# The square part of a folded two-layer product as seven half products, with a recut first load, in an f32 kernel on one core

## The chip, the core and the metric

The kernel runs on one core of one Trainium2 chip. The metric is the time that the device gives for one execution, in microseconds (us). Its engines are named as the profile names them: PE (TensorE, matrix products; PEld is its weight load), DVE (VectorE), ACT (ScalarE), POOL (GpSimd), and SP, which here only issues DMAs.

## The reference

Two layers run one after the other on x, 8 x 128 tokens of 512 numbers in f32. Each layer has a dense weight and a mixture of 8 low-rank experts of which 2 are chosen per token. Cut to what matters:

```python
def layer(x, W, Wr, A, B, bias_or_language):       # once with cond_*, once with ffn_*
    base = x @ W.T                                  # 512 x 512
    logits = x @ Wr.T                               # 8 experts; the first layer adds 5.0 to the language's
    gates = softmax_of_top_2(logits)
    h = einsum('btd,erd->bter', x, A)               # 8 experts x rank 16 = 128 columns
    return base + 2.0 * einsum('bter,bte,eor->bto', h, gates, B)   # the second layer adds b_base

out = x + layer2(layer1(x))
```

## The kernel before, in words

The dense parts of both layers and the residual are one 512 x 512 matrix C = W1·W2 + I, which the kernel makes first ("folding", `c_summed`), 128 rows (a block b) at a time, together with 136 more columns for the second layer's router and A, and 136 for the first layer's. A fifth block (b = 4) gives the first layer's B times the second layer's weights. Every f32 operand is split into a high part and a low part (`_hi`, `_lo`, type f32r); each product then takes three matmuls (high·high, high·low, low·high), which `passes` lists. ACT makes the high parts, DVE the low ones.

PE then runs, in this order, all written out by hand in its program: 30 warm-up matmuls on zeros; the folding (L461), whose first chunk of 128 inner rows comes in two pieces for each operand; eight *narrow* products of 272 columns, one per token tile (`x_product`, `narrow_summed`), from which ACT copies the results (L250); the *base* products x·C, 512 columns each (`base(t)`, L520, bank `wide_banks[t % 4]`), of tiles 0 to 2; the turn (transposition) of the gated h of layer one (`turn(0, q)`, L554), which DVE's first routing has to have made; base 3; the *second* products (L559, 256 columns, eight tiles), which give the last columns of the second layer from layer one; base 4 to 7, under which DVE runs the second routing; `turn(1, q)`; and the low-rank products of both layers (`from_hg1`, `from_hg2`, L559) for tiles 4 to 7 and then 0 to 3.

There are no pools and no scheduler: each engine runs its own list, and counts semaphores (`wait_ge`) against the others. PE, ACT and DVE take their lists strictly in order here, so a wait holds whatever stands behind it. What the change touches or its steps need: `m_split` and `s_low` (DVE, first loads), `c_high` (ACT) and `c_low` (DVE), which split a block of C out of PSUM, `route`, `gated`, `hgt_low` (DVE), `base_out` (DVE, L395, base plus bias to `sums`), `bias_put` (ACT, L256), and the last adds (L439, L443), from which SP stores.

The PE line of the square part is only this:

```python
mm = x_product(ps[:, wide_banks[t % STAY], :], t, 0, D, more=(t >= STAY))
```

which is 4 inner chunks x 3 passes = 12 matmuls of 512 columns for each of 8 tiles.

## Time and profile before

| what | value |
|---|---|
| time, median of 2 runs | 76.45 us (76.04 to 76.86) |
| the profiled execution's own time | 76.11 us |
| its span, first to last instruction | 74.3 us |
| mean granted TensorE clock in it | 1.000 |
| PE busy | 70.7 us (95%), 436 matmuls |
| PEld busy | 64.9 us (87%) |
| DVE busy | 42.7 us (57%), 110 instructions |
| ACT busy | 20.3 us (27%), 38 instructions |
| POOL busy | 0.9 us (1%), 7 instructions |
| chain that ended last | PE 95%, DVE 1% of the span |

The span stops 1.8 us short of the execution's own time, and the rest lies outside of what the trace holds. A row of the chain gives start, length, and what ran or was waited for. A row of the timeline adds, in brackets, how long the engine had stood idle before and what ended that.

### The profile page before, as it was taken

What the parts mean: (1) busy time and instruction counts of PE and PEld (TensorE: products, weight loads), DVE (VectorE), ACT (ScalarE), POOL (GpSimd) and SP (SyncE); (2) the same over time, 40 slices, a digit from 0 to 9 for tenths busy, and PEclk for the clock granted to TensorE, in tenths of its full rate; (3) what the DMA queues carried; (4) which work ended last, traced back from release to release, by engine and by line L of the source; (5) the groups of instructions that cost most, each with busy time, mean ns of one, the idle gap of its engine ahead of it and who ended that gap; (6) DMA issues with size and microseconds to landing.
All of it is one profiled execution on the core that took longest, in us unless ns stands there. A gap on an engine that the chain in (4) does not pass through costs nothing.

```text
span 74.3 us, 1105 instructions
## 1 busy us (share of the span) xinstructions
PE 70.7 (95%) x436; PEld 64.9 (87%) x436; DVE 42.7 (57%) x110; ACT 20.3 (27%) x38; POOL 0.9 (1%) x7
## 2 busy tenths in 40 slices
PE   4999999999999999999999999999999999999950
PEld 4979999999999999999888888998888889888950
DVE  0089899976579910000889019979893006296470
ACT  1532258244599332223910041001000005000000
POOL 4000000000000000000000000000000000000000
DMA  0999999971000000000000000000000000039565
GB/s 4 287 349 342 413 413 425 414 273 67 4 0 0 0 0 0 9 0 0 0 0 4 0 0 0 0 9 0 0 0 0 0 0 0 0 126 380 200 241 182
DMA packets 3604, 7.70 MB, mean 104 GB/s; under 512 B 528, under 2 KB 1296, under 8 KB 3600
## 3 DMA queue, kind: packets, MB, share of 16 engines
q1 hardware_dynamic: 3312, 7.31, 26.5%
q10 hardware_dynamic: 288, 0.33, 1.4%
q8 instruction: 3, 0.05, 0.3%
q14 instruction: 1, 0.01, 0.0%
HBM read 5.54 MB, written 2.10 MB: 103 GB/s over the span
## 4 chain that ended last, share of the span: by engine, by line
PE 95%; DVE 1%; issue 0%
PE ps L520 46%; PE ps L461 25%; PE ps L559 17%; PE ps L450 5%; PE ps L554 2%; DVE x_f L443 1%; DVE zeros L269 0%
## 5 line engine op out<-in xcount | busy, mean ns | idle before, releaser
L520 PE MATMUL ps<-r_hi,x_hi 128*128 128x272 f32 (+1 forms) x64 | 21.9, 343 | 0.0
L520 PE MATMUL ps<-r_hi,x_lo 128*128 128x272 f32 (+1 forms) x64 | 21.9, 342 | 0.0
L520 PE MATMUL ps<-r_lo,x_hi 128*128 128x272 f32 (+1 forms) x64 | 21.9, 342 | 0.0
L520 PEld LDWEIGHTS ps<-r_hi,x_lo 128*128 128x128 f32 x64 | 12.0, 188 | 1.4
L520 PEld LDWEIGHTS ps<-r_hi,x_hi 128*128 128x128 f32 x64 | 12.0, 188 | 1.3
L520 PEld LDWEIGHTS ps<-r_lo,x_hi 128*128 128x128 f32 x64 | 12.0, 188 | 1.3
L389 DVE TENSOR_TENSOR hgt_lo<-ps,hgt_hi 128x512 fp32r<-128x512 f32 x4 | 2.6, 686 | 8.9 <-ACT hgt_hi L264 8.9
L439 DVE TENSOR_TENSOR x_f<-ps,x_f 128x512 f32<-128x512 f32 x7 | 4.7, 691 | 3.1 <-PE ps L559 3.1
L264 ACT CAST hgt_hi<-ps 128x512 fp32r<-128x512 f32 x4 | 2.1, 590 | 16.0 <-PE ps L554 16.0
L400 DVE SCALAR_TENSOR_TENSOR logits<-is_lang,narrow 128x64 f32<-128x64 f32 x1 | 0.2, 227 | 9.0 <-ACT narrow L250 9.0
L250 ACT COPY narrow<-ps 128x272 f32<-128x272 f32 x8 | 3.1, 386 | 7.9 <-PE ps L520 7.9
L559 PE MATMUL ps<-bm_hi,hgt_hi 128*128 128x256 f32 (+2 forms) x17 | 5.2, 307 | 0.0
L559 PE MATMUL ps<-bm_lo,hgt_hi 128*128 128x256 f32 (+2 forms) x17 | 5.2, 304 | 0.0
L559 PE MATMUL ps<-bm_hi,hgt_lo 128*128 128x256 f32 (+2 forms) x17 | 5.2, 304 | 0.0
L461 PE MATMUL ps<-wm_hi 128*128 128x384 f32 (+1 forms) x24 | 4.9, 327 | 0.0
L298 DVE TENSOR_TENSOR x_lo<-x_f,x_hi 128x1024 fp32r<-128x1024 f32 x4 | 4.7, 1222 | 0.4 <-ACT x_hi L228 0.3
L314 DVE TENSOR_TENSOR r_lo<-ps,r_hi 128x384 fp32r<-128x384 f32 (+1 forms) x8 | 3.6, 490 | 2.2 <-ACT r_hi L237 2.2
L461 PE MATMUL ps<-wm_hi,wm_lo 128*128 128x384 f32 (+1 forms) x24 | 4.5, 311 | 0.0
L461 PE MATMUL ps<-wm_lo,wm_hi 128*128 128x384 f32 (+1 forms) x24 | 4.5, 311 | 0.0
L450 PE MATMUL ps<-zeros 128*128 128x128 bf16 x30 | 3.4, 313 | 1.0 <-DVE zeros L269 1.0
L237 ACT CAST r_hi<-ps 128x384 fp32r<-128x384 f32 (+1 forms) x8 | 3.0, 433 | 4.3 <-DVE ps L309 4.3
L461 PEld LDWEIGHTS ps<-wm_hi 128*128 128x128 f32 x24 | 3.9, 199 | 0.4 <-DVE wm_hi L273 0.3
(68 smaller groups left out, 100.3 us busy)
## 6 DMA issues: line engine op xcount, KB each, us to landing
x_f<-xt SPq DMA_DIRECT2D x4, 512.0 KB, 9.8
out<-x_f SPq DMA_DIRECT2D x7, 256.0 KB, 2.1
wm_f<-wm SPq DMA_DIRECT2D x3, 516.0 KB, 6.0
late_f<-s_late SPq DMA_DIRECT2D x1, 512.0 KB, 7.6
ar_f<-ar SPq DMA_DIRECT2D x1, 272.0 KB, 8.6
bias_all<-bias SPq DMA_DIRECT2D x1, 256.0 KB, 11.9
b_f<-b SPq DMA_DIRECT2D x1, 256.0 KB, 12.0
out<-x_f SPq DMA_DIRECT2D x2, 128.0 KB, 1.9
```

The lines of the kernel that those rows point to most:

```text
L237: nc.scalar.copy(dst, ps[:, bank, 0:hi - lo]).then_inc(c_hi_done, 1)
L250: nc.scalar.copy(narrow[:, t, :], ps[:, narrow_banks[t % 2], 0:PAIR]).then_inc(narrow_copied, 1)
L264: nc.scalar.copy(hgt_hi[n][:, q * BANK:(q + 1) * BANK], ps[:, turned_banks[n][q], :]).then_inc(hgt_hi_done, 1)
L298: nc.vector.tensor_tensor(x_lo[:, g], x_f[:, g], x_hi[:, g].bitcast(F32), ALU.subtract).then_inc(x_lo_done, 1)
L314: nc.vector.tensor_tensor(low, ps[:, bank, 0:hi - lo], high.bitcast(F32), ALU.subtract).then_inc(c_lo_done, 1)
L389: nc.vector.tensor_tensor(hgt_lo[n][:, cols], ps[:, turned_banks[n][q], :], hgt_hi[n][:, cols].bitcast(F32), ALU.subtract).then_inc(hgt_lo ...
L439: nc.vector.tensor_tensor(sums[:, t, :], ps[:, wide_banks[t % STAY], :], sums[:, t, :], ALU.add).then_inc(tile_done, 1)
L450: nc.tensor.matmul(ps[:, 7, 0:P], zeros[:, :], zeros[:, :], start=True, stop=True)
L461: mm = nc.tensor.matmul(ps[:, block_banks[b][h], 0:hi - lo], s, m[:, k, S_EARLY + lo:S_EARLY + hi], start=first, stop=last)
L520: mm = nc.tensor.matmul(dst, x_part(x_lo if low_x else x_hi, t, k), (r_lo if low_r else r_hi)[:, k, a:b], start=(k == 0 and n == 0), stop= ...
L554: mm = nc.tensor.transpose(ps[:, turned_banks[n][q], at:at + P], hg[:, t, :], ident[:, :])
L559: mm = nc.tensor.matmul(dst, (hgt_lo if low_h else hgt_hi)[n][:, t * P:(t + 1) * P], low if low_m else high, start=(first and i == 0), sto ...
```

## The change

The square part x·C is cut into halves: tokens into two (tiles 0 to 3 and 4 to 7, "A0", "A1"), the inner 512 into two, C's columns into two. In place of the eight half-size block products it computes seven, on blocks and on sums and differences of blocks: S1 to S4 of x, T1 to T4 of C. The seven are `product(...)` calls of 128 x 256 outputs. They are added up in PSUM in running sums, from which ACT and DVE take copies between one product and the next (`p1_out`, `p6_added`, `p5_added`, `p7_copied`, `p4_added`).

Who makes the sums: POOL S1 and S2 (four adds of 512 columns), DVE S3, S4 (1,024 columns) and T1 to T4 (512 columns). ACT makes the high part of each, DVE the low part. ACT copies C out of PSUM unrounded as well (`c_f`, eight copies of 256 columns). The new tiles lie in the places of `wm_f`, `wm_hi`, `wm_lo` and `late_*`, which are read no more by then. The output tiles go 0 to 7 in order, with 7 in two halves.

Apart from that: the folding's two column groups are 256 and 392 wide, in place of 384 and 264; the first piece of the left operand is 128 columns in place of 256; the second chunk comes in two transfers, one from SP's queue and one from ACT's; the warm-up takes 27 matmuls on a constant that the preamble has written, in place of 30 on zeros that DVE sets.

```diff
...
-HALF_A = 3 * P
+HALF = D // 2
+HALF_A = HALF
...
-WARM_UP = 30
+WARM_UP = 27
...
-        S0_CUT = 2 * P
+        S0_CUT = P
...
+        S1, S2, S4, S3 = range(4)
+        T2, T1, T3, T4 = range(4)
+        T_READY = {T3: 1, T1: 2, T2: 3, T4: 4}
...
-            for k in range(1, KC):
+            a, b = wm1_cols[0]
+            sp.dma_start(wm_f[:, 1, a:b], wm[0, :, a:b]).then_inc(wm1_in[0], 16)
+            for k in range(2, KC):
                 sp.dma_start(wm_f[:, k, :], wm[k - 1]).then_inc(wm_in[k], 16)
...
+            pool.wait_ge(m_lo_done, m_pieces_to(KC - 1))
+            pool.wait_ge(s_lo_done, s_pieces_to(KC - 1))
...
+            for g in range(2):
+                nc.gpsimd.tensor_tensor(s_f[:, S1, g], x_block(1, 0)[:, g], x_block(1, 1)[:, g],
+                                        ALU.add).then_inc(s12_summed, 1)
+            for g in range(2):
...
+            pool.wait_ge(s12_summed, 2)
+            for g in range(2):
+                nc.gpsimd.tensor_tensor(s_f[:, S2, g], s_f[:, S1, g], x_block(0, 0)[:, g],
+                                        ALU.subtract).then_inc(s12_summed, 1)
...
+            a, b = wm1_cols[1]
+            act.dma_start(wm_f[:, 1, a:b], wm[0, :, a:b]).then_inc(wm1_in[1], 16)
...
+                    if b < KC:
+                        a = D if lo and b < 2 else lo
+                        nc.scalar.copy(c_f[:, b, lo:lo + HALF], ps[:, bank, 0:HALF]).then_inc(c_copied, 1)
+                        nc.scalar.copy(r_hi[:, b, a:hi], ps[:, bank, a - lo:hi - lo]).then_inc(c_hi_done, 1)
...
+            act.wait_ge(c_summed, BLOCKS)
+            narrow_out(0)
+            narrow_out(1)
+            s_high(S1)
+            s_high(S2)
+            narrow_out(2)
+            t_high(T2)
+            t_high(T1)
+            narrow_out(3)
...
+            narrow_out(4)
+            narrow_out(5)
+            s_high(S4)
+            narrow_out(6)
+            narrow_out(7)
...
+            act.wait_ge(t_summed, 4)
+            p1_out(0)
+            p1_out(1)
+            exp(0)
+            p1_out(2)
+            p1_out(3)
+            s_high(S3)
+            t_high(T3)
...
+            for h, (a, b) in enumerate(m0_cols):
+                dve.wait_ge(wm1_in[h], 16)
+                m_split(1, a, b, h + 3)
+            s_low(1, 0, S_EARLY, s_pieces_to(1))
...
+            for b in range(EARLY):
+                c_diagonal(b)
...
+            dve.wait_ge(c_copied, 2 * KC)
+            b00, b01, b10, b11 = (c_f[:, 2 * i:2 * i + 2, l * HALF:(l + 1) * HALF] for i in range(2) for l in range(2))
+            nc.vector.tensor_tensor(t_f[:, T3], b11, b01, ALU.subtract).then_inc(t_summed, 1)
+            nc.vector.tensor_tensor(t_f[:, T1], b01, b00, ALU.subtract).then_inc(t_summed, 1)
+            dve.wait_ge(t_summed, 1)
+            nc.vector.tensor_tensor(t_f[:, T2], t_f[:, T3], b00, ALU.add).then_inc(t_summed, 1)
+
...
+            s_split_low(S1)
+            s_split_low(S2)
+            t_split_low(T2)
+            t_split_low(T1)
+            dve.wait_ge(s12_summed, 4)
+            nc.vector.tensor_tensor(s_f[:, S4], x_block(0, 1), s_f[:, S2], ALU.subtract).then_inc(s_summed, 1)
+            nc.vector.tensor_tensor(s_f[:, S3], x_block(0, 0), x_block(1, 0), ALU.subtract).then_inc(s_summed, 1)
+            dve.wait_ge(t_summed, 3)
+            nc.vector.tensor_tensor(t_f[:, T4], b10, t_f[:, T2], ALU.subtract).then_inc(t_summed, 1)
...
+            s_split_low(S4)
             dve.wait_ge(bias_in, 16)
-            dve.wait_ge(x_lo_done, GROUPS)
-            base_out(0)
+            dve.wait_ge(s_summed, 2)
+            for t in range(STAY):
+                dve.wait_ge(p6_summed, t + 1)
+                nc.vector.tensor_tensor(c10[:, t], ps[:, wide_banks[t], HALF:], bias_all[:, 0:HALF],
+                                        ALU.add).then_inc(p6_added, 1)
+            s_split_low(S3)
...
+            second_out(0)
+            t_split_low(T3)
+            second_out(1)
+            t_split_low(T4)
...
             route(1)
             gated(1, 0)
...
+            for n in (0, 1):
+                late_out(n)
...
+            nc.vector.tensor_tensor(c11, c11, p7_kept, ALU.add).then_inc(sums_step, 1)
...
+            for z in range(2):
+                dve.wait_ge(p4_summed, z + 1)
+                mine = c10[:, 2 * z:2 * z + 2]
+                nc.vector.tensor_tensor(mine, ps[:, z_banks[z], :].rearrange("p (t c) -> p t c", t=2), mine,
+                                        ALU.add).then_inc(p4_added, 1)
...
-            pe.wait_ge(zeros_set, 1)
             for _ in range(WARM_UP):
-                nc.tensor.matmul(ps[:, 7, 0:P], zeros[:, :], zeros[:, :], start=True, stop=True)
+                nc.tensor.matmul(ps[:, 7, 0:P], ones, ones, start=True, stop=True)
...
-            def base(t):
-                if t < 4:
-                    pe.wait_ge(c_lo_done, 2 * KC)
-                else:
-                    pe.wait_ge(base_copied, t - 3)
-                mm = x_product(ps[:, wide_banks[t % STAY], :], t, 0, D, more=(t >= STAY))
-                if t < STAY:
-                    mm.then_inc(base_summed, 1)
+            def product(dst, t, left, right, clears):
+
+                for c in range(2):
+                    for n, (low_x, low_r) in enumerate(passes):
+                        mm = nc.tensor.matmul(dst, left(low_x, t, c), right(low_r, c),
+                                              start=(clears and c == 0 and n == 0), stop=(c == 1 and n == 2),
+                                              skip_group_check=True)
+                return mm
...
-                    pe.wait_ge(late_added, 2)
+                    pe.wait_ge(late_added, 4)
...
-            for t in range(STAY - 1):
-                base(t)
+            pe.wait_ge(c_lo_done, 2 * KC)
+            for t in range(STAY):
+                product(right_half(t), t, a_block(0, 0), b_block(0, 0), True).then_inc(p1_summed, 1)
+            for t in range(STAY):
+                pe.wait_ge(p1_copied, t + 1)
+                product(left_half(t), t, a_block(0, 1), b_block(1, 0), False)
+            pe.wait_ge(sx_lo_done, S2 + 1)
+            pe.wait_ge(t_lo_done, T2 + 1)
+            for t in range(STAY):
+                product(right_half(t), t, s_block(S2), t_block(T2), False).then_inc(p6_summed, 1)
             turn(0, 0)
             turn(0, 1)
-            base(STAY - 1)
+            pe.wait_ge(sx_lo_done, S1 + 1)
+            pe.wait_ge(t_lo_done, T1 + 1)
+            for t in range(STAY):
+                pe.wait_ge(p6_added, t + 1)
+                product(right_half(t), t, s_block(S1), t_block(T1), False).then_inc(p5_summed, 1)
...
-            for t in range(STAY, TILES):
-                base(t)
+            pe.wait_ge(sx_lo_done, S4 + 1)
+            for t in range(STAY):
+                pe.wait_ge(p5_added, t + 1)
+                product(right_half(t), t, s_block(S4), b_block(1, 1), False)
+            pe.wait_ge(sx_lo_done, S3 + 1)
+            pe.wait_ge(t_lo_done, T3 + 1)
+            pe.wait_ge(late_added, 2)
+            for t in range(STAY):
+                mm = product(z_half(t), t, s_block(S3), t_block(T3), t % 2 == 0)
+                if t % 2:
+                    mm.then_inc(p7_summed, 1)
+            pe.wait_ge(t_lo_done, T4 + 1)
+            for t in range(STAY):
+                if t % 2 == 0:
+                    pe.wait_ge(p7_copied, t // 2 + 1)
+                mm = product(z_half(t), t, a_block(1, 1), t_block(T4), False)
+                if t % 2:
+                    mm.then_inc(p4_summed, 1)
             turn(1, 0)
             turn(1, 1)
...
-            for t in range(STAY - 1):
-                pe.wait_ge(tile_done, t + 1)
+            for t in range(STAY, LAST):
+                pe.wait_ge(hgt_lo_done, 4)
+                pe.wait_ge(tile_done, t - STAY + 1)
                 from_hg2(t, True, False)
...
```

Names in the instruction orders below: `wm_f`, `wm_hi`, `wm_lo` of 1,024 columns are S, its high and low part; `t_f`, `t_hi`, `t_lo` the same of T. ACT, while PE runs the narrow products (L250 before, L319 now):

```order
L237 CAST bm_hi<-ps 128x264
L250 COPY narrow<-ps 128x272 [waits narrow_summed] x8
L252 CAST b_hi<-b_f 128x512 [waits b2_in]
L256 COPY x_f<-bias_all 128x4x392 [waits x_lo_done,bias_in]
L261 ACTIVATE exps<-below_max 128x64 [waits below_max_done]
```

```order
L319 COPY narrow<-ps 128x272 [waits narrow_summed]
L326 CAST wm_hi<-wm_f 128x1024 [waits s12_summed] x2
L319 COPY narrow<-ps 128x272 [waits narrow_summed]
L330 CAST t_hi<-t_f 128x512 [waits t_summed] x2
L319 COPY narrow<-ps 128x272 [waits narrow_summed]
L342 CAST b_hi<-b_f 128x512 [waits b2_in]
L319 COPY narrow<-ps 128x272 [waits narrow_summed] x2
L326 CAST wm_hi<-wm_f 128x1024 [waits s_summed]
L319 COPY narrow<-ps 128x272 [waits narrow_summed] x2
```

Casts that wait for POOL and DVE now stand between the narrow copies, two of them ahead of the copy of tile 2. DVE, from the first gated h (L380 before, L532 now) to the second routing (L422, L592):

```order
L380 TENSOR_TENSOR hg<-narrow,gates 128x512
L395 TENSOR_TENSOR x_f<-ps,bias_all 128x512 [waits base_summed,x_lo_done,bias_in]
L389 TENSOR_TENSOR hgt_lo<-ps,hgt_hi 128x512 [waits hgt_hi_done] x2
L395 TENSOR_TENSOR x_f<-ps,bias_all 128x512 [waits base_summed] x3
L411 TENSOR_TENSOR b_lo<-b_f,b_hi 128x512 [waits b2_hi_done]
L420 TENSOR_TENSOR narrow<-ps,narrow 128x2x136 [waits second_summed] x4
L422 COPY logits<-narrow 128x64 [waits second_added]
```

```order
L532 TENSOR_TENSOR late_f<-narrow,gates 128x512
L462 TENSOR_TENSOR wm_lo<-wm_f,wm_hi 128x1024 [waits sx_hi_done]
L566 TENSOR_TENSOR x_f<-ps,bias_all 128x256 [waits p6_summed,s_summed,bias_in]
L566 TENSOR_TENSOR x_f<-ps,bias_all 128x256 [waits p6_summed] x3
L462 TENSOR_TENSOR wm_lo<-wm_f,wm_hi 128x1024 [waits sx_hi_done]
L541 TENSOR_TENSOR hgt_lo<-ps,hgt_hi 128x512 [waits hgt_hi_done] x2
L572 TENSOR_TENSOR x_f<-ps,bias_all 128x256 [waits p5_summed] x4
L580 TENSOR_TENSOR narrow<-ps,narrow 128x2x136 [waits second_summed]
L467 TENSOR_TENSOR t_lo<-t_f,t_hi 128x512 [waits t_hi_done]
```

The low part of the turned h (`hgt_lo`), which the second products need, now stands behind four adds that wait for the sixth product and behind a split of 1,024 columns.

## Rows read from the trace of the kernel before

**Rows 1.** The chain of waits in order of time: start, length, what.

```profile
0.99 3.38 PE ps L450 x30
4.40 18.37 PE ps L461 x120
22.77 20.48 PE ps L520 x132
43.25 0.87 PE ps L554 x8
46.92 2.83 PE ps L559 x24
49.74 11.13 PE ps L520 x48
...
61.74 10.00 PE ps L559 x54
```

**Rows 2.** DMA issues of the first chunk: KB each, us from issue to landing.

```profile
wm_f<-m ACTq DMA_DIRECT2D x1, 192.0 KB, 3.2
...
wm_f<-s SPq DMA_DIRECT2D x1, 128.0 KB, 3.0
```

**Rows 3.** Timeline of the first chunk on PE, then DVE: start, length, merged.

```profile
4.40 1.43 PE L461 MATMUL ps<-wm_hi 128*128 128x384 f32 x6
5.67 1.05 PE L461 MATMUL ps<-wm_lo,wm_hi 128*128 128x384 f32 x6
...
7.46 0.34 PE L461 MATMUL ps<-wm_hi 128*128 128x384 f32 x1
...
3.99 0.36 DVE L273 CAST wm_hi<-wm_f 128x384 fp32r<-128x384 f32 x1 [3.06 <-DMA wm_f<-m]
4.85 0.29 DVE L273 CAST wm_hi<-wm_f 128x264 fp32r<-128x264 f32 x1
5.18 0.43 DVE L275 TENSOR_TENSOR wm_lo<-wm_f,wm_hi 128x264 fp32r<-128x264 f32 x1
```

**Rows 4.** Timeline of ACT: narrow copies, 1,024-column casts, first turn.

```profile
21.70 2.01 ACT L228 CAST x_hi<-x_f 128x1024 fp32r<-128x1024 f32 x2
25.84 0.39 ACT L250 COPY narrow<-ps 128x272 f32<-128x272 f32 x1 [1.13 <-PE ps L520]
28.87 0.39 ACT L250 COPY narrow<-ps 128x272 f32<-128x272 f32 x1 [1.13 <-PE ps L520]
43.72 1.07 ACT L264 CAST hgt_hi<-ps 128x512 fp32r<-128x512 f32 x2 [6.34 <-PE ps L554]
```

**Rows 5.** Timeline of DVE, from the last x splits to the end.

```profile
21.84 3.50 DVE L298 TENSOR_TENSOR x_lo<-x_f,x_hi 128x1024 fp32r<-128x1024 f32 x3 [0.33 <-ACT x_hi L228]
26.16 0.22 DVE L342 TENSOR_TENSOR is_lang<-expert,ids_all 128x64 f32<-128x64 int32 x1
35.42 0.23 DVE L400 SCALAR_TENSOR_TENSOR logits<-is_lang,narrow 128x64 f32<-128x64 f32 x1 [9.03 <-ACT narrow L250]
39.09 1.29 DVE L380 TENSOR_TENSOR hg<-narrow,gates 128x512 f32<-128x512 f32 x2
44.34 1.29 DVE L389 TENSOR_TENSOR hgt_lo<-ps,hgt_hi 128x512 fp32r<-128x512 f32 x2 [3.37 <-ACT hgt_hi L264]
49.78 0.44 DVE L420 TENSOR_TENSOR narrow<-ps,narrow 128x272 f32<-128x272 f32 x1 [0.27 <-PE ps L559]
53.89 1.29 DVE L380 TENSOR_TENSOR hg<-narrow,gates 128x512 f32<-128x512 f32 x2
55.74 0.71 DVE L431 TENSOR_TENSOR x_f<-ps,bias_all 128x240 f32<-128x240 f32 x2
```

**Rows 6.** The last piece of x: issue (duration ns, first and last start), then landing times.

```profile
L191 SPq DMA_DIRECT2D x_f<-xt x3: 448/486/738, 4.5 to 5.8; - x3
...
DMA to landing us min/median/max: 1.7/2.1/10.6
```

**Rows 7.** Timeline of POOL: its largest instruction.

```profile
1.13 0.29 POOL L209 TENSOR_SCALAR_AFFINE_SELECT ident<-ident 128x128 f32<-128x128 f32 x1
```

More of the change, by code:

```diff
@@ L390, in hgt_low, with bias_of, late_out @@
                                             hgt_hi[n][:, cols].bitcast(F32), ALU.subtract).then_inc(hgt_lo_done, 1)
-            def base_out(t):
-                dve.wait_ge(base_summed, t + 1)
-                nc.vector.tensor_tensor(sums[:, t, :], ps[:, wide_banks[t % STAY], :], bias_all[:, :],
-                                        ALU.add).then_inc(base_copied, 1)
+            halves = [sums[:, i * STAY:(i + 1) * STAY, l * HALF:(l + 1) * HALF] for i in range(2) for l in range(2)]
+            c00, c10, c11 = halves[0], halves[2], halves[3]
+            def bias_of(l):
+                return bias_all[:, l * HALF:(l + 1) * HALF].unsqueeze(1).to_broadcast([P, STAY, HALF])
+            def late_out(n):
+                tiles = slice(n * PER_SECOND, (n + 1) * PER_SECOND)
+                part = ps[:, second_banks[n], :].rearrange("p (t c) -> p t c", c=AHEAD)
+                nc.vector.tensor_tensor(sums[:, tiles, LATE:], part[:, :, 0:D - LATE], sums[:, tiles, LATE:],
+                                        ALU.add).then_inc(late_added, 1)
             dve.wait_ge(narrow_copied, TILES)
@@ L424, in _ @@
             gated(1, 0)
-            dve.wait_ge(base_copied, STAY)
-            for n in range(TILES // PER_SECOND):
-                tiles = slice(n * PER_SECOND, (n + 1) * PER_SECOND)
-                part = ps[:, second_banks[n], :].rearrange("p (t c) -> p t c", c=AHEAD)
-                on = (sums[:, tiles, LATE:] if n * PER_SECOND < STAY else
-                      bias_all[:, LATE:].unsqueeze(1).to_broadcast([P, PER_SECOND, D - LATE]))
-                nc.vector.tensor_tensor(sums[:, tiles, LATE:], part[:, :, 0:D - LATE], on,
-                                        ALU.add).then_inc(late_added, 1)
+            dve.wait_ge(bias_put, 1)
@@ L433, in _ @@
+            for n in (0, 1):
+                late_out(n)
+            dve.wait_ge(b2_hi_done, 1)
+            nc.vector.tensor_tensor(b2_lo[:, :], b2_f[:, :], b2_hi[:, :].bitcast(F32),
+                                    ALU.subtract).then_inc(b2_lo_done, 1)
+            dve.wait_ge(p1_copied, STAY)
+            nc.vector.tensor_tensor(c00, p1_kept, bias_of(0), ALU.add).then_inc(sums_step, 1)
             hgt_low(1)
-            dve.wait_ge(bias_put, 1)
             dve.wait_ge(late_added, TILES // PER_SECOND)
-            for n, t in enumerate(lora_order):
-                dve.wait_ge(lora_summed, n + 1)
+            dve.wait_ge(p7_copied, 2)
@@ L512, in x_part, with x_product @@
                 return part[:, g, k, at:at + P]
[L514 removed]
+            def x_product(dst, t, a, b):
                 for k in range(KC):
@@ L521, in x_product @@
                                               (r_lo if low_r else r_hi)[:, k, a:b],
-                                              start=(k == 0 and n == 0), stop=(not more and k == KC - 1 and n == 2))
+                                              start=(k == 0 and n == 0), stop=(k == KC - 1 and n == 2))
                 return mm
```

246 lines of the change are left out of this document (171 added, 75 removed).

## The prediction

> **What bounds the kernel now.** I read the chain of waits first [rows 1]. It is PE from the first warm-up to the last matmul, with no helper in between: each row begins where the one before it ends. So a shorter PE program shortens the kernel, microsecond for microsecond, as long as no helper takes PE's place. Then I read the timelines of ACT and DVE [rows 4, 5] for the brackets: how long each had been idle, and what ended that. DVE waits 9.03 us for the narrow copies, ACT 6.34 us for the turn; these are the gaps into which new work can go. Last the first chunk [rows 2, 3], the only stage where PE depends on DMA.
>
> **The square part.** A base product is 12 matmuls of 512 columns. Four tiles, 48 matmuls, take 11.13 us [rows 1], 0.232 each, 2.78 a tile; eight tiles take 22.26. One of the seven new products is four tiles x 2 inner chunks x 3 passes = 24 matmuls of 256 columns. The second products are exactly that, 24 of 256 columns, in 2.83 us [rows 1], 0.118 each. Seven take 19.81. **The gain is 22.26 - 19.81 = 2.45 us**, not the eighth (2.78) that the arithmetic promises, since a half-width matmul costs 51% of a full one. The low-rank products keep their number and widths, so the tail of 10.00 us stays. The turns stay too (0.87).
>
> **Who must keep up.** All times are on the clock of the trace of before.
>
> *POOL.* It cannot begin S1 before the last piece of x has landed: issued at 5.8, the longest landing 10.6 [rows 6], so 16.4. No two-input add of POOL stands in the trace. Its nearest row is a 128-column select in 0.29 us [rows 7]; four times the columns make 1.16, so four adds 4.6, done at 21.1. ACT wants S1 after the copy of narrow tile 1, at 25.84 + 0.39 = 26.2 [rows 4], and S2 at 27.2. The lower bound for an add is DVE's own rate, 3.50/3/2 = 0.58 for 512 columns [rows 5]; an upper one is worked out among the rivals. I take 1.16, of which nothing shows. The Trainium skill, GPSIMD Engine Reference, section 3.1, gives 4,497 ns for a two-input f32 add of 2,048 columns; by that page the estimate is 1.12 us an add and the sum is the same.
>
> *A rule that speaks against the change.* DVE's splits of x begin at 21.84 [rows 5], and have both inputs in SBUF; until then DVE mostly reads PSUM. The Trainium skill, SBUF — State Buffer, section Who interferes with whom, says that a DVE instruction with two SBUF inputs and a POOL instruction that reads SBUF block each other in full. By the times above POOL is done before those splits, so the rule would change nothing; it bites if POOL starts late or is slow.
>
> *C's blocks on ACT.* Eight copies of 256 columns come on top, some 0.3 us each, 2.5 in all; against that DVE now adds the first three diagonals at once, so ACT no longer waits for each. I expect ACT to reach the x casts at most 0.5 later than before. The narrow product of tile 2 needs x's next split only at about 25.6, and the earliest such split was under way at 21.84, so this is free.
>
> *ACT in the narrow products.* Tiles come every (28.87 - 25.84)/2 = 1.51 us. Behind the copy of tile 1 (26.2) ACT casts S1 and S2, 2.01 us together [rows 4], and copies tile 2 by 28.6. PE's tile 4 waits for that copy and would start at about 28.7, just before ACT was free to copy tile 3 (28.87). The slack is 0.1 us. Then two casts of 512 columns (1.07, the price of the two in the turn) and the copy of tile 3, done at 30.1, against PE's tile 5 at 30.2. Zero to 0.3 us of waiting here; I take 0.1.
>
> *DVE before the first routing.* From 26.2, where is_lang now ends [rows 5], it has four operations of 1,024 columns and six of 512: 7 x 1.17 = 8.2 us, up to 34.6, before the logits, which start at 35.42 when the last narrow copy comes. It fits with 0.8 to spare. Even 2.5 us of delay would do no harm: the routing and gating end at 40.4, and PE's turn comes at 43.25, after products P1, P2 and P6 (8.49 us, where three bases took 8.35).
>
> *DVE between the turn and the second products.* P6 ends at about 43.3, so its last add is done at 43.9, the split of S3 at 45.1, and `hgt_low` (1.29) at 46.4. PE, which before needed that at 46.92, is covered by P5 (2.83 where base 3 was 2.80), to 46.9. Slack 0.5 us.
>
> *The second routing.* Four P5 adds, four narrow adds, two T splits and two late adds (0.4, 0.44, 0.6 and 0.35 each, by column count from rows 5; 5.3 in all, from 46.4) are done at about 51.6; the logits of before began right behind the narrow add of 49.78 + 0.44. Logits to the end of gating took 55.18 - 50.2 = 5.0 us [rows 5]; the two late adds that `turn(1)` now waits for as well cost 0.71. Ready: 57.3. PE's cover falls from four bases (11.13) to three products (8.49), so it arrives at 49.75 + 8.49 = 58.2. Slack 0.9 us, where it was 5.7.
>
> *The tail.* Two adds of 512 columns for P4 (0.7 each) stand between the output adds of tiles 3 and 4. DVE makes them while PE computes tiles 4 and 5; it catches up by tile 6. Free.
>
> **The first chunk.** The first DVE cast is of 256 columns for 384: 0.36 becomes at most 0.29. Its transfer is 128 KB for 192 KB, 3.0 us for 3.2 [rows 2]. PE can start 0.27 earlier, at 4.13. But the other piece grows to 392 columns: its cast (0.36) stands behind the split of the first (0.43, at 4.45 at the earliest), and its transfer has 64 KB more, some 0.2 us, which puts the high part at 4.8 to 5.05. Behind it stand the remaining matmuls of the chunk. Twelve take 7.46 - 5.67 = 1.79 [rows 3], so the chunk's eighteen take 2.69, less the three of 256 columns (0.35): 2.33. The chunk ends at 7.2 to 7.45, where it ended at 7.46. The gain is 0 to 0.25; I take 0.1. Shorter warm-up and no wait for zeros move nothing by themselves: PE waits for data at 4.40 either way. The second chunk's two transfers carry the same bytes; its products follow the first's without a gap now, so an earlier arrival finds PE busy.
>
> **The sum**, against the profiled execution's 76.11 (span 74.3 and 1.8 around it): 76.11 - 2.45 - 0.1 + 0.1 = 73.66. **I forecast 73.7 us.** The median of the two runs is 76.45, so this is 3.6% under it, 3.2% under the profiled one. About 2% of a median, 1.5 us here, is what a measurement can tell from no change: below 74.9 counts as faster, above 78.0 as slower.
>
> **Rivals.** *A thin cover breaks.* Every slack above but the first routing's is 0.9 us or less and stands on durations added end to end. If DVE runs 1 to 1.5 us behind my account from the turn on (handoffs between ACT, DVE and PE that I put at nothing), PE waits 0.5 to 1 us ahead of the second products, and 0.1 to 0.6 ahead of `turn(1)`, of which the first wait gives most back: 74.2 to 75.1. For it: DVE's list grows by some twenty operations. Against it: the brackets show handoffs of a tenth or two.
>
> *The warm-up no longer carries PE to its high clock.* Thirty matmuls of 128 columns take 3.38 us, 0.113 each [rows 1]: that is the 1.2 GHz level, while 256 columns in 0.118 is the 2.4 GHz level. The granted clock, 1.000 for the whole span, does not show this change of level. The first six real matmuls took 1.27, the later six 0.9 each [rows 3], so the rise came among them. Now 27 end at about 3.8 and PE stands still until 4.13; before, the pause was 0.03. If that puts the rise off by the whole first chunk, it costs up to 2.69 more, 2.3 after what the chunk loses already: 76.0, no change. Against it: warm-up also begins some 0.2 earlier. The Trainium skill, TensorE: Matmul & The Clock Gate, Part 1, has the low level as the default that sustained activity releases; by that rule a short pause should matter little, and no row here shows a pause.
>
> *POOL is slow (the slower side).* ACT takes its list in order, so `narrow_out(2)` stands behind the cast of S2, and PE's narrow tile 4 behind that copy. With p the time of one add, S2 is there at 16.4 + 4p, PE goes on at 16.4 + 4p + 1.0 + 0.4, and waits whatever of that lies past 28.7. This passes the gain of 2.5 at p = 3.35 us, 2.9 times the row's rate. At p = 4.6 (four times the rate) PE loses 7.5: 78.7, slower than before. The DVE splits that it would then meet make it likelier, once p is over 1.4.
>
> **How the numbers follow.** My forecast, 0.75: by its own bounds 73.3 (a quarter us from the first chunk, no waits) to 74.3 (none from it, 0.5 of waits). Thin cover 0.13, half of it over 74.9. Clock 0.07. POOL 0.04. The rest, 0.01, is unknown. An execution can lie 0.4 off the median (76.04 to 76.86), which widens both ends. I give 73.0 to 75.1. Faster 0.81, same 0.15, slower 0.04.
>
> **What would show it.** The chain stays PE throughout; the products' line has 168 matmuls in about 19.8 us; the last matmul starts at about 69.0. POOL's adds last 1.2 and end near 21; the copy of narrow tile 2 ends near 28.6; `hgt_low` near 46.4; the second gating near 56.6. I am wrong if a DVE or ACT line stands in the chain with more than 0.5 us, if the 256-column products take more than 0.125 a matmul, or if the first chunk takes more than 3.1 us.

## The result, and the profile after

| | before | after |
|---|---|---|
| median | 76.82 us (76.04 to 77.04, 10 executions) | 74.71 us (74.16 to 75.56, 11 executions) |
| ratio, 95% interval | | 0.9739 (0.9693 to 0.9786) |
| the profiled execution | 76.11, span 74.3 | 75.70, span 73.8 |
| PE busy | 70.7 us, 436 matmuls | 70.1 us, 505 matmuls |
| DVE busy | 42.7 us | 57.8 us (78%) |
| ACT busy | 20.3 us | 29.8 us (40%) |
| POOL busy | 0.9 us | 6.0 us |

The changed kernel is faster by 2.6%, 2.1 us. The forecast was 73.7, a whole microsecond lower; the range (73.0 to 75.1) holds the median. A ratio compares only executions within 1.5% of the fastest of their kernel (six of twelve in e2, two of six in e5 and e11, four of ten in e10), while medians and ranges are given over all of them, since in some of the kernels below the higher executions are the finding. The profiled execution of after, which is not among its eleven, is longer than any of them.

The chain of waits of the kernel after, to set beside [rows 1] (start, length, what):

```profile
1.17 2.86 DMA wm_f<-s
4.03 0.02 issue
4.05 0.41 ACT wm_hi L284
4.47 0.04 issue
4.51 20.42 PE ps L645 x119
24.93 12.10 PE ps L712 x96
37.03 8.42 PE ps L732 x72
...
46.33 2.76 PE ps L732 x24
49.09 2.83 PE ps L772 x24
51.91 8.30 PE ps L732 x72
60.22 0.87 PE ps L767 x8
61.09 9.98 PE ps L772 x54
```

Read it in two parts. From the narrow products on, PE still follows PE without a gap, and the seven products take 8.42 + 2.76 + 8.30 = 19.48 us where the eight base tiles took 22.26. The gain is 2.78, the whole eighth. Ahead of the narrow products the chain is new: it comes in through a load and a cast of ACT, and the folding, which is the same arithmetic, takes 20.42 where it took 18.37. The narrow products start at 24.93; in [rows 1] the folding ended at 22.77. **This execution loses 2.2 us in the opening and gains 2.8 in the square.**

The opening on PE's timeline (start, length, merged matmuls; the last row is ACT's), to set beside [rows 3]:

```profile
0.77 3.04 PE L634 MATMUL ps<-const-bfloat16-1.0 128*128 128x128 bf16 x27 [0.77 <-PEq L888]
3.87 2.42 PE L645 MATMUL ps<-wm_hi 128*128 128x256 f32 x6
6.09 1.82 PE L645 MATMUL ps<-wm_lo,wm_hi 128*128 128x256 f32 x6
7.71 1.82 PE L645 MATMUL ps<-wm_hi,wm_lo 128*128 128x256 f32 x6
9.33 1.37 PE L645 MATMUL ps<-wm_hi 128*128 128x256 f32 x6
10.54 1.05 PE L645 MATMUL ps<-wm_lo,wm_hi 128*128 128x256 f32 x6
...
4.05 0.40 ACT L284 CAST wm_hi<-wm_f 128x256 fp32r<-128x256 f32 x1 [0.33 <-DMA wm_f<-s]
```

Six folding matmuls (three of 256 and three of 392 columns) follow each other after 0.88 us at the 2.4 GHz level, from 10.54 on, and after 1.62 at the 1.2 GHz level, from 6.09 to 9.33. In [rows 3] the twelve from 5.67 on already take 1.79, 0.9 for six. So PE runs some five microseconds longer at the low level. The granted clock reads 1.00 through all of it, as it did before.

The other rows that the prediction named (timelines of POOL, ACT, DVE):

```profile
16.55 2.55 POOL L266 TENSOR_TENSOR wm_f<-x_f 128x512 f32<-128x512 f32 x2 [15.12 <-DMA x_f<-xt]
19.27 2.54 POOL L272 TENSOR_TENSOR wm_f<-wm_f,x_f 128x512 f32<-128x512 f32 x2 [0.17 <-POOL wm_f L266]
...
30.17 0.39 ACT L319 COPY narrow<-ps 128x272 f32<-128x272 f32 x1
...
46.96 1.28 DVE L541 TENSOR_TENSOR hgt_lo<-ps,hgt_hi 128x512 fp32r<-128x512 f32 x2
...
56.70 1.29 DVE L532 TENSOR_TENSOR late_f<-narrow,gates 128x512 f32<-128x512 f32 x2
```

A POOL add takes 1.27 to 1.30 us. With the 2.2 us of the opening taken off, the copy of narrow tile 2 ends at 28.4 (forecast 28.6), `hgt_low` at 46.1 (46.4), the second gating at 55.8 (56.6). No helper stands in the chain after the first chunk but the last add.

### The profile page after: what moved, and what is told of

Same layout as the page of the kernel before. It is cut to its first block, busy times and chain, and to the rows that moved or that the text cites. A ratio compares the mean times of both kernels' runs of the same rounds, so it can differ in the third digit from the quotient of the medians.

```text
span 73.8 us, 1308 instructions
## 1 busy us (share of the span) xinstructions
PE 70.1 (95%) x505; PEld 68.6 (93%) x505; DVE 57.8 (78%) x133; ACT 29.8 (40%) x60; POOL 6.0 (8%) x11
## 4 chain that ended last, share of the span: by engine, by line
PE 90%; DMA 4%; DVE 1%; ACT 1%; SPq 1%; issue 0%
PE ps L645 28%; PE ps L732 26%; PE ps L772 17%; PE ps L712 16%; DMA wm_f<-s 4%; PE ps L767 2%; DVE x_f L628 1%; ACT wm_hi L284 1%; SPq L231 1%
## 5 line engine op out<-in xcount | busy, mean ns | idle before, releaser
L712 PE MATMUL ps<-r_hi,x_hi 128*128 128x272 f32 x32 | 9.3, 290 | 0.0
L712 PE MATMUL ps<-r_hi,x_lo 128*128 128x272 f32 x32 | 9.3, 289 | 0.0
L712 PE MATMUL ps<-r_lo,x_hi 128*128 128x272 f32 x32 | 9.2, 288 | 0.0
L732 PE MATMUL ps<-t_hi,wm_hi 128*128 128x256 f32 x24 | 6.7, 280 | 0.0
L732 PE MATMUL ps<-t_hi,wm_lo 128*128 128x256 f32 x24 | 6.6, 277 | 0.0
L732 PE MATMUL ps<-t_lo,wm_hi 128*128 128x256 f32 x24 | 6.6, 277 | 0.0
L645 PE MATMUL ps<-wm_hi 128*128 128x256 f32 (+1 forms) x24 | 6.1, 382 | 0.2
L712 PEld LDWEIGHTS ps<-r_lo,x_hi 128*128 128x128 f32 x32 | 6.0, 188 | 0.0
L712 PEld LDWEIGHTS ps<-r_hi,x_lo 128*128 128x128 f32 x32 | 6.0, 188 | 0.0
L712 PEld LDWEIGHTS ps<-r_hi,x_hi 128*128 128x128 f32 x32 | 6.0, 188 | 0.0
```

The lines of the kernel that those rows point to most:

```text
L645: mm = nc.tensor.matmul(ps[:, block_banks[b][h], 0:hi - lo], s, m[:, k, S_EARLY + lo:S_EARLY + hi], start=first, stop=last)
L712: mm = nc.tensor.matmul(dst, x_part(x_lo if low_x else x_hi, t, k), (r_lo if low_r else r_hi)[:, k, a:b], start=(k == 0 and n == 0), stop= ...
L732: mm = nc.tensor.matmul(dst, left(low_x, t, c), right(low_r, c), start=(clears and c == 0 and n == 0), stop=(c == 1 and n == 2), skip_grou ...
```

## The experiments

Theory: the square gives all that it promised, and the recut opening takes part of it back, by way of PE's clock level. Rivals: the opening is only this execution's bad luck; the loss comes from one of the cuts or from the second chunk's two transfers; the helpers slow the middle. All kernels in one table; "before" is the kernel before, run in between on the same chip, in 17 executions each time.

| | kernel | median, range (executions) | before | ratio, 95% |
|---|---|---|---|---|
| e1 | after, 34 warm-up matmuls | 74.43, 73.66 to 75.16 (6) | 76.57 | 0.9684 (0.9624 to 0.9744) |
| e2 | before, the new warm-up | 77.18, 75.98 to 78.42 (12) | 76.57 | 0.9983 (0.9938 to 1.0027) |
| e3 | after, left operand's first piece 256 | 74.56, 73.89 to 74.95 (6) | 76.57 | 0.9728 (0.9671 to 0.9785) |
| e4 | the square alone | 73.87, 73.5 to 74.09 (6) | 76.57 | 0.9643 (0.9594 to 0.9693) |
| e5 | after, one transfer for chunk two | 75.59, 74.35 to 76.22 (6) | 76.28 | 0.9782 (0.9698 to 0.9865) |
| e6 | e1, e3 and e5 together | 74.25, 73.58 to 74.67 (6) | 76.28 | 0.9695 (0.9636 to 0.9753) |
| e7 | e4 with 34 on the constant | 73.91, 73.51 to 74.1 (6) | 76.28 | 0.966 (0.9618 to 0.9703) |
| e8 | before, two transfers | 76.86, 76.2 to 77.13 (12) | 76.28 | 1.0048 (1.0013 to 1.0083) |
| e9 | e4, POOL's adds three times | 86.11, 85.51 to 86.73 (4) | 76.44 | 1.1252 (1.1189 to 1.1316) |
| e10 | e4, one DVE split three times | 77.19, 75.53 to 77.66 (10) | 76.44 | 0.998 (0.9925 to 1.0035) |
| e11 | e4 with 27 on the constant | 75.04, 73.54 to 75.31 (6) | 76.44 | 0.9656 (0.9586 to 0.9725) |
| e12 | e4 with two transfers | 74.07, 73.57 to 74.68 (6) | 76.44 | 0.9662 (0.962 to 0.9704) |

**e4, the square alone.** The seven products with every load and the warm-up as before (the column groups 256 and 392 stay, since C is cut there):

```diff
-WARM_UP = 27
+WARM_UP = 30
...
+            nc.vector.memset(zeros[:, :], 0.0).then_inc(zeros_set, 1)
...
-        S0_CUT = P
+        S0_CUT = 2 * P
-        m0_cols = tuple((S_EARLY + lo, S_EARLY + hi) for lo, hi in HALVES)
+        m0_cols = ((S_EARLY, S_EARLY + 3 * P), (S_EARLY + 3 * P, S_EARLY + M_COLS))
...
-            for k in range(2, KC):
+            for k in range(1, KC):
                 sp.dma_start(wm_f[:, k, :], wm[k - 1]).then_inc(wm_in[k], 16)
```

> The seven half products behind the loads and the warm-up of before (pieces of 384 and 264 and of 256 and 128 columns, second chunk in one transfer, 30 warm-ups on zeros). Both theories: the square gives its 2.8 us undiminished, 74.0, ratio 0.963. If the new front is worth something or costs nothing: 0.974 or above, as the changed kernel.

73.87 us, 2.70 under the kernel before, and no execution over 74.09. Its chain:

```profile
5.25 17.69 PE ps L640 x117
22.94 12.18 PE ps L707 x96
35.12 8.42 PE ps L727 x72
...
44.41 2.76 PE ps L727 x24
...
50.00 8.43 PE ps L727 x72
```

The narrow products start at 22.94 (before: 22.77), and the square's rows are those of the kernel after. So the square is worth its 2.7 us by itself and the opening of the change takes back 0.8 us of the median, by the ratios 0.0096 of 76.6, 0.7 us. The two intervals only touch, and the lowest execution of the kernel after (74.16) lies above the highest of e4, so chance is an unlikely reason.

**e1 to e3, single parts of the opening.** e1 and e3 undo one each in the changed kernel, e2 does one in the kernel before:

```diff
-WARM_UP = 27
+WARM_UP = 34
```

> Clock theory (the pause between the last warm-up and the first chunk's matmuls keeps TensorE at its lower level into the third chunk): 34 warm-ups reach to about 4.4, no pause is left, the first six matmuls take 1.3 and the next six 0.9 each as in the kernel before; time 0.6 to 1.0 us under the changed kernel, ratio to before about 0.963. Data theory (the first chunk is late because the second piece of its left operand, 256 columns, lands at 4.03): nothing changes, 0.974, or 0.1 us slower since three matmuls start later.

```diff
-WARM_UP = 30
+WARM_UP = 27
...
-                nc.tensor.matmul(ps[:, 7, 0:P], zeros[:, :], zeros[:, :], start=True, stop=True)
+                nc.tensor.matmul(ps[:, 7, 0:P], ones, ones, start=True, stop=True)
```

> The kernel before with the change's warm-up alone (27 on the constant). Clock theory: a pause of 0.7 us opens ahead of the first real matmul at 4.40, the rise comes later in many executions; 0.3 to 1.5 us slower than before, ratio 1.004 to 1.02. Data theory: the first matmul waits for its data either way, ratio 1.000.

```diff
-        S0_CUT = P
+        S0_CUT = 2 * P
```

> The changed kernel with the first piece of the left operand 256 columns wide again. Data theory: the second block's matmul no longer waits for a piece that lands at 4.03, the first chunk ends about 0.3 us earlier, ratio about 0.970. Clock theory: the standstill between 4.0 and 4.5 goes, the pause after the warm-up stays; between the changed kernel's 0.974 and 0.965, and the rise still late in some executions.

e2 tells most. Its twelve executions fall into two groups, six from 75.98 to 76.8 and six from 77.57 to 78.42; the kernel before has none above 77.05 in the seventeen beside it. The trace of e2 is that of an execution of the lower group (76.8); in it the high level comes at 6.7 us from the span's start, where it came at about 5.0 in [rows 3]. The upper group was not traced. e1 and e3 each give back little (their intervals hold the changed kernel's 0.9739). e1's timeline shows why one part is not enough:

```profile
3.98 0.36 PE L645 MATMUL ps<-wm_hi 128*128 128x256 f32 x1
4.95 1.04 PE L645 MATMUL ps<-wm_hi 128*128 128x256 f32 x5 [0.61 <-ACT wm_hi L284]
5.84 1.04 PE L645 MATMUL ps<-wm_lo,wm_hi 128*128 128x256 f32 x6
6.72 1.04 PE L645 MATMUL ps<-wm_hi,wm_lo 128*128 128x256 f32 x6
8.35 0.59 PE L645 MATMUL ps<-wm_hi 128*128 128x256 f32 x3 [0.59 <-ACT wm_hi L287]
```

Here the high level comes within the warm-up (its last matmuls follow each other after 0.06 us for 0.107), and PE now stands still for data: 0.61 us after a single matmul, for the second piece of the left operand, and 0.59 for the second chunk. With the high level early, the loads bind.

**e5, one transfer for the second chunk**, the rest as after:

```diff
-            a, b = wm1_cols[0]
-            sp.dma_start(wm_f[:, 1, a:b], wm[0, :, a:b]).then_inc(wm1_in[0], 16)
-            for k in range(2, KC):
+            for k in range(1, KC):
                 sp.dma_start(wm_f[:, k, :], wm[k - 1]).then_inc(wm_in[k], 16)
```

> The changed kernel with the second chunk in one transfer again, all else as changed. Transfer theory (two queues make the second chunk land at 6.8 and 7.6 instead of 5.7, since the third chunk's transfer now shares the engines with its second part): it lands at 5.7 again; 0.3 to 0.9 us faster than the changed kernel, most in the executions in which TensorE reaches its high level early; ratio to before about 0.967, fastest execution near 73.3. If the clock alone is to blame: as the changed kernel, 0.972.

It was not faster: 75.59, four of six above 75.5. In its trace the chunk landed no earlier than the two transfers do after (7.8 us from the span's start, against 6.8 and 7.6), and the low level lasted to some 8.5. So one transfer doesn't bring the chunk earlier by itself, and the split as such isn't shown to cost anything here.

**e6 and e7, all but the constant and the right operand's cut, and that cut too.** e6 is e1, e3 and e5 in one. e7 undoes the cut of the right operand's first piece as well, and so is e4 with the warm-up of e1 in place of its own:

```diff
-        m0_cols = tuple((S_EARLY + lo, S_EARLY + hi) for lo, hi in HALVES)
+        m0_cols = ((S_EARLY, S_EARLY + 3 * P), (S_EARLY + 3 * P, S_EARLY + M_COLS))
```

> The changed kernel with 34 warm-ups, the first left piece of 256 columns and the second chunk in one transfer; the cuts of 256 and 392 columns and the constant stay. If clock and transfer together make up the front's loss, they are both gone: 73.4 to 73.8, ratio 0.960 or less, spread of the executions under 0.7 us. If the cut of 256 and 392 costs by itself: above 73.9, as the square alone or worse.

> The seven half products with all loads as before, and 34 warm-ups on the preamble's constant in place of 30 on zeros. Clock theory: warm-up starts 0.2 earlier and has no pause; the high level comes at the latest as before, 73.5 to 73.8, ratio about 0.960, at most 0.3 better than with 30 on zeros (0.964). Transfer theory says nothing of it: 0.964.

74.25 and 73.91. What is left between them, 0.3 us, lies inside the intervals; e7 is e4 over again. So 34 matmuls on the constant are worth what 30 on the zeros are. e7's chain shows the one place where the helpers do bind, the narrow products: by way of DVE's splits of x and ACT's casts it comes to a copy that PE waits for:

```profile
21.95 4.41 DVE x_lo L409 x3
...
30.14 0.29 ACT narrow L314
...
30.48 4.80 PE ps L703 x36
```

PE's 96 narrow matmuls take 12.42 us here, 12.18 in e4 and 12.10 in the kernel after.

**e8 and e12, the two transfers alone**, in the kernel before and in e4:

```diff
-            for k in range(1, KC):
+            cut = S_EARLY + 2 * P
+            sp.dma_start(wm_f[:, 1, 0:cut], wm[0, :, 0:cut]).then_inc(wm_in[1], 16)
+            for k in range(2, KC):
...
+            act.dma_start(wm_f[:, 1, cut:], wm[0, :, cut:]).then_inc(wm1b_in, 16)
```

(e12 has the change's own lines, from `wm1_cols`.)

> The kernel before with the second chunk in two transfers, one from each queue, and nothing else (the split of the right operand waits for both). Transfer theory: the chunk lands at about 7.6 instead of 5.7, TensorE, which wants it at 7.46, stands still for 0.6 to 1.2 us: ratio 1.008 to 1.016. If two queues carry the same bytes as fast as one: 1.000.

> The kernel of e4 with the second chunk in two transfers, from SP's queue and from ACT's, cut and split as the change does it; the first chunk and the warm-up as before. If two transfers cost what they cost in the kernel before (e8: 0.35 us, second chunk's last byte at 7.0 in place of 5.7), 74.2 to 74.3. If they are free, as the prediction has it and as e5 would have it, 73.9. Where the chunk lands late, PE stands still ahead of it at about 6.7 to 7.2.

e8 is slower by 0.5% (0.1 to 0.8%), e12 within 0.2 us of e4. In e12's trace the two parts landed at 5.6 and 5.8, in e8's at 6.8 and 7.0, in that of the kernel after at 6.8 and 7.6, with the issues at 1.64 or 1.65 in all three. Over all fourteen traces it isn't the number of transfers that parts early from late: the chunk's last byte is there at 5.7 to 7.0 in the nine whose right operand is cut as before, and at 7.3 to 8.8 in the five with first pieces of 256 and 392 columns (after, e1, e3, e5 and e6). The new cut thus goes with a later second chunk, by one trace of each kernel; why it does, no run shows. e8's traced execution (77.04, 0.93 above the traced one of the kernel before) has no stand for the chunk: PE starts 0.11 later and its folding takes 19.14 us for 18.37, with the high level at about 6.9 in place of 5.0. What the two transfers themselves cost stays open between nothing and 0.6 us. In e1 and e3 PE does wait for the chunk (landed at 8.8 and 8.6), but these have the new cut too.

**e11, the warm-up alone in e4.** 27 matmuls on the constant; from e7 it differs in one number:

```diff
-WARM_UP = 34
+WARM_UP = 27
```

> The kernel of e4 with the changed warm-up alone: 27 matmuls on the constant for 30 on the zeros, loads as in the kernel before. With 34 on the constant (e7) it took 73.91. If what costs is the pause between the 27th matmul and the first data, as in e2, about half of the executions lie 1.5 to 2 us higher, near 75.5, and the others near 73.9. If e2's two clusters came of something else, all lie at 73.5 to 74.2.

75.04, four of six from 74.92 to 75.31 and the others at 73.54 and 74.25. e7 has no execution above 74.1. Their openings, e11 first:

```profile
0.77 3.04 PE L625 MATMUL ps<-const-bfloat16-1.0 128*128 128x128 bf16 x27 [0.77 <-PEq L879]
4.30 2.15 PE L636 MATMUL ps<-wm_hi 128*128 128x256 f32 x6 [0.48 <-DVE wm_hi L384]
6.24 1.82 PE L636 MATMUL ps<-wm_lo,wm_hi 128*128 128x256 f32 x6
7.86 1.52 PE L636 MATMUL ps<-wm_hi,wm_lo 128*128 128x256 f32 x6
9.22 1.06 PE L636 MATMUL ps<-wm_hi 128*128 128x256 f32 x6
```

```profile
0.77 3.56 PE L625 MATMUL ps<-const-bfloat16-1.0 128*128 128x128 bf16 x34 [0.77 <-PEq L879]
4.37 0.62 PE L636 MATMUL ps<-wm_hi 128*128 128x256 f32 x3
5.17 0.81 PE L636 MATMUL ps<-wm_hi 128*128 128x392 f32 x3 [0.18 <-DVE wm_hi L384]
5.81 1.04 PE L636 MATMUL ps<-wm_lo,wm_hi 128*128 128x256 f32 x6
```

The folding begins at the same time, 4.30 and 4.37. In e11 PE stood still for 0.48 us ahead of it, in e7 it did not; e11 then needs 4.92 us for its first eighteen matmuls, at the low level for most of them, and e7 is at the high level from 3.9 on, within the warm-up. Seven small matmuls, on data nobody reads, are worth 1.1 us of the median, by the four higher executions, of which one was traced. Whether it is the stand or the missing matmuls that put the rise off isn't shown, since the edit changes both.

The matmuls' start-to-start times date the rise in all fourteen traces, one execution each (us from the span's start):

| warm-up | the high level comes at |
|---|---|
| 34 on the constant | 3.6 (e1), 3.9 (e7), 6.7 (e6) |
| 30 on the zeros | 3.7 (e12), 4.0 (e4), 4.7 (e10), 5.0 (before), 6.2 (e9), 6.9 (e8) |
| 27 on the constant | 4.0 (e3), 6.7 (e2), 8.4 (e5), 8.9 (e11), 10.0 (after) |

It varies with every warm-up, and only with 27 does it come later than 7. So the warm-up is one part of the opening that costs. The loads are the other: where the high level comes early in spite of them, as in e1 and e3, PE stands for the left operand's second piece and for the second chunk. How the changed kernel's loss divides between the two, these runs don't say. With the same 27 the changed kernel's first data come 0.4 us earlier than e11's (3.87), and its median is 0.3 lower.

**e9, the third rival's price.** Each of POOL's four adds in e4 done three times:

```diff
             for g in range(2):
+                for n in range(2):
+                    nc.gpsimd.tensor_tensor(s_f[:, S1, g], x_block(1, 0)[:, g], x_block(1, 1)[:, g],
+                                            ALU.add).then_inc(pool_again, 1)
+                    pool.wait_ge(pool_again, 2 * g + n + 1)
                 nc.gpsimd.tensor_tensor(s_f[:, S1, g], x_block(1, 0)[:, g], x_block(1, 1)[:, g],
                                         ALU.add).then_inc(s12_summed, 1)
```

> The kernel of e4 (seven products, loads and warm-up of the kernel before: 73.87 us), with each of POOL's four adds done three times over; the results are the same. By the third rival of the prediction, ACT's list makes PE wait: the first add of e4 starts at 17.57 and one takes 1.27, so the twelfth ends at about 32.9; with the cast of S2 (1.0) and the copy of narrow tile 2 (0.39) PE goes on with its narrow tile 4 at about 34.3, where it went on at about 28.7. That is 5.5 us, and the time 79.4, slower than the kernel before (76.5). The rival to this: ACT's order binds nothing, because PE has other work or because the wait is given back later (DVE has its sums and splits done by then, and the first routing had 3 us to spare): less than 1 us, under 75.

86.11, 12.2 us over e4. The wait is where it was said to be, and is longer; behind it comes a cost that no theory had. Timelines of PE, POOL and DVE, and the granted clock in 40 slices of 2.1 us:

```profile
38.88 0.56 PE L716 MATMUL ps<-r_hi,x_hi 128*128 128x272 f32 x1 [9.52 <-ACT narrow L324]
39.24 0.43 PE L716 MATMUL ps<-r_lo,x_hi 128*128 128x272 f32 x1
...
23.57 2.15 POOL L269 TENSOR_TENSOR wm_f<-x_f 128x512 f32<-128x512 f32 x1
25.89 4.28 POOL L276 TENSOR_TENSOR wm_f<-wm_f,x_f 128x512 f32<-128x512 f32 x2 [0.17 <-POOL wm_f L269]
...
22.40 6.63 DVE L421 TENSOR_TENSOR x_lo<-x_f,x_hi 128x1024 fp32r<-128x1024 f32 x3 [0.38 <-ACT x_hi L298]
...
PEclk9999999999999999555569999999999999999999
```

First, the adds that meet DVE's splits take 2.15 and DVE's three splits 6.63, where alone they take 1.27 to 1.30 and 3.50 [rows 5]; the twelfth add ends at 37.4, and PE stands still for 9.52 us. With the time that each of the four then takes, (37.37 - 16.82)/4 = 5.14, the prediction's formula lets PE go on at 16.82 + 4 x 5.14 + 1.0 + 0.4 = 38.8; it went on at 38.88. Second, the clock falls during the stand, and PE goes on at the low level: the four narrow tiles that are left take 8.45 us, where four take 6.1 in e4 (12.18 for eight). That is 2.4 us more, and 9.5 + 2.4 is nearly all of the 12.2 that it lost.

**e10, the first rival's price.** DVE's split of S3, just ahead of `hgt_low`, three times over:

```diff
+            dve.wait_ge(sx_hi_done, S3 + 1)
+            for n in range(2):
+                nc.vector.tensor_tensor(sx_lo[:, S3], s_f[:, S3], sx_hi[:, S3].bitcast(F32),
+                                        ALU.subtract).then_inc(dve_again, 1)
+                dve.wait_ge(dve_again, n + 1)
             s_split_low(S3)
             hgt_low(0)
```

> The kernel of e4, with DVE's split of S3 (1.17 us, just ahead of the low part of the turned h) done three times over; the results are the same. By the account of the thin cover the 2.34 us go against a slack of 0.84 there in e4 (the low part of the turned h ends at 46.33, PE starts the second products at 47.17), and PE stands still 1.5 us ahead of them: 75.4. If PE has more cover than the trace says, or the delay is given back at the second turn, under 74.5. If the second routing's cover goes too, both waits add up, and it is over 76.

77.19, 3.3 over e4. Its chain, and the granted clock in 40 slices of 1.9 us:

```profile
46.30 1.23 DVE wm_lo L457
47.52 1.21 DVE hgt_lo L536 x2
48.73 0.14 issue
48.87 4.59 PE ps L773 x24
...
PEclk9999999999999999999999999955999999999999
```

DVE enters the chain, and PE stands still for 1.85 us ahead of the second products (1.5 expected). The 24 second products then take 4.59 where they take 2.83, 1.76 more, with the clock granted at a half. Six of ten executions lie from 77.16 to 77.66, with a mean granted clock of 0.977; the four others (75.53 to 76.66) are granted 1.000, without the fall. None of these four was traced, and three of them lie 0.7 to 0.9 us above what e4 and the stand add up to (75.7), which stays open.

## Why the prediction was right in its range and wrong in its middle

*The square.* Right in mechanism, too small by an eighth of its size: 2.45 forecast, 2.78 measured, 2.70 in the time of e4. The step that was mis-sized is "a half-width matmul costs 51% of a full one": it took 0.118 from the second products, and the products' 256 columns take 19.48/168 = 0.116, half of 0.232. The second products still take 2.83 in the kernel after, where the 24 matmuls of P5 take 2.76: the row taken for a model was the dearer one.

*The helpers.* As forecast. POOL's adds take 1.27 to 1.30 for 1.16. The slack ahead of the second products is 0.85 (0.5 forecast), that ahead of `turn(1)` 1.6 (0.9), and ACT's waits in the narrow products, put at 0 to 0.3, don't show in the kernel after (12.10 us for the 96 matmuls), and are 0.1 and 0.3 in e4 and e7. The rule that a DVE instruction with two SBUF inputs and a POOL instruction that reads SBUF block each other (the Trainium skill, SBUF — State Buffer, section Who interferes with whom) was said to change nothing, since POOL would be done before the splits of x. That holds in the traces of after and of e10, where POOL starts at 16.55 and 16.63: the splits take 3.50 us. The prediction's own condition, that it bites if POOL starts late, came true in those of e4, e12 and e7, where POOL waits for x about a microsecond longer and starts at 17.5 to 17.8. There the two meet; in e4:

```profile
20.29 2.56 POOL L270 TENSOR_TENSOR wm_f<-wm_f,x_f 128x512 f32<-128x512 f32 x2 [0.17 <-POOL wm_f L264]
...
22.02 4.17 DVE L412 TENSOR_TENSOR x_lo<-x_f,x_hi 128x1024 fp32r<-128x1024 f32 x3 [0.38 <-ACT x_hi L289]
```

The three splits take 4.17 for 3.50 [rows 5], 0.67 more for 0.83 us of overlap. In e7 they take 4.41 and stand in the chain, which is where its 0.3 us of waiting comes from. By that rule e9's longer adds and splits are to be expected, and its trace agrees in that both grow (2.15 and 6.63 us); that each blocks the other in full it doesn't show.

*The first chunk.* This step failed: "the gain is 0 to 0.25; I take 0.1". It cost 0.7 to 0.85 us of the median, and 2.2 in the profiled execution. Two statements in it were wrong. "Shorter warm-up and no wait for zeros move nothing by themselves: PE waits for data at 4.40 either way": e11 and e2 show that the data do come at about the same time (4.30 and 4.20) and that the high level comes later in the traced executions; that it does so in about half or more of all is read from their times. And the account followed only the right operand. The first piece of the left operand, 128 columns, serves block 0 alone; blocks 1 and 2 wait for the second, which landed at 4.03 and was cast by 4.45 (the head of the chain after). PE started at 3.87, earlier than the 4.13 forecast, and had to wait again after a single matmul, until 4.51 (the chain counts 119 of the 120 from there). The first chunk took from 3.87 to 9.33, 5.5 us, for the 3.1 beyond which the prediction called itself wrong. That an earlier second chunk would find PE busy holds in this trace, but only because of the low level: in e1 PE stands 0.59 us for it. (Two sums were a little off and change nothing: the chunk's end by its own terms is 4.8 to 5.05 plus 2.33, 7.1 to 7.4; and `is_lang` ends at 26.4 in [rows 5], where 26.2 is written.)

*The clock rival* is thus what happened, at a chance of 0.07 and in part: the price in a bad execution (2.05 us more for the folding) is near the 2.3 worked out, but not all executions pay it. The prediction set against it that no row showed a pause, and a page's rule by which a short one should matter little (the Trainium skill, TensorE: Matmul & The Clock Gate, Part 1: the low level is the default, which sustained activity releases). The rule itself stands in these traces, all of which begin at 0.107 us a warm-up matmul and rise later; the inference that the shorter warm-up is therefore harmless does not (e11). That the pause as such does it is not shown: in the kernel after, PE stood for only 0.06 us behind the 27th matmul (3.81 to 3.87) before its first real one, and has the latest rise of all, in e3 it stood for 0.17 and is at the high level from 4.0, and in e6 no pause follows the 34th and the low level still lasts to about 6.7. What sets whether an execution pays stays open.

*The other two rivals* did not come true. Where they were made to, the waits stood where they were said to stand: 1.85 us for 1.5 expected in e10, and 9.52 for 5.5 in e9, since each add took longer than alone; with the adds' real time the formula gives the moment. Both left out that PE falls to the low level after such a stand, which added 2.4 and 1.8 us in the traced executions.

The sum of the changes, then: where -2.45 - 0.1 + 0.1 stood, the runs say -2.8 for the square, +0.7 for the opening and nothing for the waits, -2.1 in all, which is the difference of the two medians. That is 0.35 of the missing microsecond. The other 0.7 is the base: the profiled execution's 76.11, against which the sum was made, lies that far under the 76.82 that the kernel before took beside the changed one. That the range still holds the median is in part luck: the opening's 0.7 to 0.85 was not in it, its upper end had been widened for waits that did not come and for the spread of the executions, and the square's extra 0.33 paid for nearly half of the loss. The best version here is e4 or e7, 73.87 and 73.91: the square with the old loads, and a warm-up of 30 or 34 matmuls.

## What to carry to other kernels

Seven half products for eight pay in full where PE is the bound and ACT, DVE and POOL have gaps to make and take apart the sums; check each helper's slack, for once PE does wait there, it pays the wait and, in all executions of e9 and six of ten of e10, some two microseconds more at the low clock. Don't shorten a warm-up because the data come at the same time either way: in e4's kernel 34 matmuls cost no more than 30, and 27 cost 1.1 us of the median. A smaller first piece helps only if what PE needs next is there by the time that it is done with that piece; here PE waited after one matmul.

## What the runs showed of the hardware

- PE fell to the low level in the middle of the kernel after standing still for 1.85 us (e10; six of ten executions show the fall in their mean granted clock, 0.977) and for 9.52 us (e9, all four by their mean granted clock of 0.92 to 0.939), and the granted clock shows it there as a half. In the opening it reads 1.00 while matmuls run at half rate.
- Executions of one kernel can fall into two groups some 1.6 us apart when only the warm-up is changed: those of e2 lie at 76.0 to 76.8 and 77.6 to 78.4. Over all traces the high level comes between 3.6 and 10.0 us, and each microsecond that it comes later costs 0.4 to 0.5 of one: the folding takes 18.37 us with the rise at 5.0 (before), 19.14 at 6.9 (e8), and, with the columns cut 256 and 392, 20.20 at 8.9 (e11).
- The second chunk, issued at 1.64 or 1.65, had landed by 5.7 in e4, 6.7 in e11 and 7.8 in e5, as one transfer of 516 KB, third in SP's queue each time. Its last byte came at 5.7 to 7.0 in nine traces with first pieces of 384 and 264 columns in ACT's queue, and at 7.3 to 8.8 in five with 256 and 392.
- A POOL add of 512 f32 columns takes 1.27 to 1.30 us alone and up to 2.15 beside DVE instructions with two SBUF inputs; DVE's 1,024-column splits take 1.17 alone (3.50/3) and 2.2 beside such adds (6.63/3).
